# Image rounds with 96 rows or columns of the array in four small matmuls

### What does this kernel compute?

```python
attn = softmax(einsum('bqd,bkd->bqk', Q, K) * scale)          # 8 heads of 16, over 272 tokens
probs = softmax(xf @ Wr.T + br)
top2_prob, top2_idx = top_k(probs, 2)
comb = zeros((n, 8)).at[arange(n)[:, None], top2_idx].add(top2_prob)
h = gelu(einsum('nd,edh->enh', xf, W1) + b1, approximate=False)
o = einsum('enh,ehd->end', h, W2) + b2[:, None, :]
y = einsum('ne,end->nd', comb, o)
```

### Which lines change?

The operands of four kinds of matmul in the image rounds are widened to 96 with zeros. The maxima's stationary operand has 96 columns in place of 3, and their result 96 rows of PSUM, of which 3 are read as before. The gate transposes' stationary operand has 96 columns in place of 24. The gate broadcasts and the bias matmuls contract over 96 rows in place of 24. Five memsets at the start set the padded tiles to zero; the numbers written into them later are the same as before.

```diff
--- before.py
+++ after.py
@@ -48,6 +48,7 @@
 
 PARTS = 3
 GATES = PARTS * E1
+WIDE = 96
 LAST = 2 * E1
 GROUPS = ((0, 0, 3), (3 * DH, 1, 2), (5 * DH, 2, 1))
 BLOCKS = 6 * DH
@@ -111,12 +112,12 @@
         w2_s = sb("w2_s", [128, E1, 2, D])
         b2_s = sb("b2_s", [GATES, D])
         b2_left = sb("b2_left", [GATES, D])
-        b2_h = sb("b2_h", [GATES, PARTS, D], bf16)
+        b2_h = sb("b2_h", [WIDE, PARTS, D], bf16)
         wp_s = sb("wp_s", [128, 3 * D + H])
         ident_s = sb("ident_s", [128, 128])
         tri_s = sb("tri_s", [128, E1, E1])
         erow_s = sb("erow_s", [GATES, E1, 128])
-        erow_h = sb("erow_h", [GATES, E1, 128], bf16)
+        erow_h = sb("erow_h", [WIDE, E1, 128], bf16)
         pos_s = sb("pos_s", [128, LX])
         mean_w = sb("mean_w", [128, 128])
         ones_s = sb("ones_s", [128, 128])
@@ -149,7 +150,7 @@
         vaug = sb("vaug", [RT, H, 3, DH + 1])
         nmx = sb("nmx", [RT, 2, 3])
         nleft = sb("nleft", [RT, 3])
-        nparts = sb("nparts", [RT, 2, 3, PARTS], bf16)
+        nparts = sb("nparts", [RT, 2, 3, WIDE], bf16)
         pT = sb("pT", [RT, H, 3, L])
         ctxu = sb("ctxu", [CTX_ROWS, 2, L])
         cfm = sb("cfm", [128, L])
@@ -166,8 +167,9 @@
         rank = sb("rank", [RT, 3, E1])
         comb = sb("comb", [RT, 3, E1])
         comb_left = sb("comb_left", [RT, 3, E1])
-        comb_parts = sb("comb_parts", [RT, 3, PARTS, E1], bf16)
-        combT = sb("combT", [GATES, 2, L], bf16)
+        comb_wide = sb("comb_wide", [RT, 3, WIDE], bf16)
+        comb_parts = comb_wide[:, :, 0:GATES].rearrange("p t (c e) -> p t c e", c=PARTS)
+        combT = sb("combT", [WIDE, 2, L], bf16)
         gl = sb("gl", [128, 2, 2, L])
         hs = sb("hs", [128, E1, 2, L])
         h2 = sb("h2", [128, L])
@@ -277,7 +279,7 @@
         loads = [(tokw_s, tok_w), (vec_s, vecs), (wqkv_s, wqkv), (wo_s, wo), (wr_s, wr), (br_s, br), (w1_s, w1),
                  (w2_s, w2), (b2_s, b2), (wp_s, wp), (ident_s, ident), (tri_s, tri), (erow_s, expert_rows),
                  (pos_s, pos)]
-        NSET = 9
+        NSET = 14
 
         block = ctx.enter_context(nc.Block())
 
@@ -474,7 +476,7 @@
                     else:
                         pe.wait_ge(proj_out, (i - 3) * 3)
                     for t, s in TILES:
-                        last = mm(P[0:GATES, 6, s:s + RT], comb_parts[:, t, :, :].rearrange("p c e -> p (c e)"),
+                        last = mm(P[0:WIDE, 6, s:s + RT], comb_wide[:, t, :],
                                   ident_h[0:RT, 0:RT], start=True, stop=True)
                     last.then_inc(comb_tr, 1)
                 elif k == 12 and ends:
@@ -600,7 +602,7 @@
                 if h:
                     pe.wait_ge(max_row, b * H + h)
                 for t, (k0, nk) in enumerate(KT):
-                    last = mm(P[0:PARTS, 5, k0:k0 + nk], nparts[0:nk, h % 2, t, :], ident_h[0:nk, 0:nk],
+                    last = mm(P[0:WIDE, 5, k0:k0 + nk], nparts[0:nk, h % 2, t, :], ident_h[0:nk, 0:nk],
                               start=True, stop=True)
                 last.then_inc(max_tr, 1)
 
@@ -863,7 +865,7 @@
                     deviation(ln_y, slice(0, 1))
                 elif k == 10 and there(i - 2):
                     act.wait_ge(comb_tr, i - 1)
-                    A(combT[:, p, :], P[0:GATES, 6, 0:L], ACT.Copy).then_inc(combT_ready, 1)
+                    A(combT[0:GATES, p, :], P[0:GATES, 6, 0:L], ACT.Copy).then_inc(combT_ready, 1)
 
             def take(b, t, f):
 
@@ -1154,17 +1156,19 @@
             V.memset(eps_s[:, :], 1e-5).then_inc(consts_set, 1)
             V.memset(mhalf_s[:, :], -0.5).then_inc(consts_set, 1)
             V.memset(ks[BLOCKS:ROWS, :, :, :], 1.0).then_inc(consts_set, 1)
+            for wide in (erow_h[:, :, :], b2_h[:, :, :], combT[:, :, :], nparts[:, :, :, :], comb_wide[:, :, :]):
+                V.memset(wide, 0.0).then_inc(consts_set, 1)
             V.memset(vd[:, :, :], 1.0).then_inc(consts_set, 1)
             V.memset(P[:, :, :], 0.0).then_inc(consts_set, 1)
             dve.wait_ge(consts_in, 16 * len(loads))
-            dve.wait_ge(consts_set, 7)
-            V.tensor_copy(erow_h[:, :, :], erow_s[:, :, :])
+            dve.wait_ge(consts_set, 12)
+            V.tensor_copy(erow_h[0:GATES, :, :], erow_s[:, :, :])
             b2_chain = Chain(dve, b2_step, PARTS)
-            b2_chain.link(V.tensor_copy(b2_h[:, 0, :], b2_s[:, :]))
-            b2_chain.link(V.tensor_tensor(b2_left[:, :], b2_s[:, :], b2_h[:, 0, :], ALU.subtract))
-            b2_chain.link(V.tensor_copy(b2_h[:, 1, :], b2_left[:, :]))
+            b2_chain.link(V.tensor_copy(b2_h[0:GATES, 0, :], b2_s[:, :]))
+            b2_chain.link(V.tensor_tensor(b2_left[:, :], b2_s[:, :], b2_h[0:GATES, 0, :], ALU.subtract))
+            b2_chain.link(V.tensor_copy(b2_h[0:GATES, 1, :], b2_left[:, :]))
             b2_chain.end()
-            V.tensor_tensor(b2_h[:, 2, :], b2_left[:, :], b2_h[:, 1, :], ALU.subtract)
+            V.tensor_tensor(b2_h[0:GATES, 2, :], b2_left[:, :], b2_h[0:GATES, 1, :], ALU.subtract)
             V.tensor_copy(ident_h[:, :], ident_s[:, :]).then_inc(consts_set, 1)
             V.tensor_scalar(pos_s[:, 1:LX], pos_s[:, 1:LX], vec("tok_b"), None, ALU.add).then_inc(pos_ready, 1)
             V.tensor_scalar(h0[:, :, 0:1], pos_s[:, 0:1].unsqueeze(1).to_broadcast([128, 2, 1]), vec("cls"), None,
```

### What does the profiler show before the change?

One profiled execution on the slowest core, in us unless ns is written; L12 is line 12 of the kernel. 1 busy time (PEld: TensorE's weight loads), 2 busy tenths in 40 slices (PEclk: granted clock), 3 DMA queues, 4 the chain that ended last, 5 costly groups with the idle time before them and its releaser, 6 DMA issues. The chain is left out here.

```text
span 4776.3 us, 135635 instructions
## 1 busy us (share of the span) xinstructions
PE 4273.0 (89%) x50498; PEld 3248.0 (68%) x50498; DVE 2877.3 (60%) x5179; ACT 2280.3 (48%) x4908; POOL 1883.9 (39%) x3632
## 2 busy tenths in 40 slices
PE   6999999999999999999999999849899899996666
PEld 4666666666666666666666666638788888886555
DVE  3566666666666666666666666546567567664555
ACT  2455555555555555555555555423333333332333
POOL 3355555555555555555555555422122122110000
PEclk7899999999999999999999999955555555556666
DMA  6546465555646464655556464142232232211221
GB/s 91 63 69 84 68 83 69 82 71 79 81 68 86 66 85 68 82 69 82 70 80 79 70 85 62 40 110 51 60 70 55 60 73 52 67 36 54 70 65 57
DMA packets 724089, 336.24 MB, mean 70 GB/s; under 512 B 570332, under 2 KB 663604, under 8 KB 723404
## 3 DMA queue, kind: packets, MB, share of 16 engines
q1 hardware_dynamic: 723788, 331.75, 44.2%
HBM read 197.34 MB, written 134.25 MB: 69 GB/s over the span
## 5 line engine op out<-in xcount | busy, mean ns | idle before, releaser
L1144 DVE TENSOR_TENSOR hs<-gl,P 128x544 f32<-128x544 f32 x512 | 368.2, 719 | 530.7 <-PE P L655 530.7
L1113 DVE TENSOR_REDUCE nmx<-P 91x3 f32<-91x816 f32 x512 | 512.5, 1001 | 213.0 <-PE P L530 205.6
L566 PE MATMUL P<-x,w_s 128*128 128x272 f32 x2048 | 584.2, 408 | 0.0
L573 PE MATMUL P<-hs,w_s 128*128 128x272 f32 x2048 | 579.9, 407 | 0.0
L911 ACT ACTIVATE gl<-P,vec_s 128x272 f32<-128x272 f32 x1024 | 436.7, 482 | 252.1 <-PE P L566 249.3
L1554 POOL TENSOR_TENSOR gram<-gram,mask_s 128x512 f32<-128x512 f32 x136 | 184.9, 1360 | 825.6 <-ACT gram L1479 825.6
L930 ACT ACTIVATE pT<-P 91x816 f32<-91x816 f32 x512 | 433.3, 846 | 81.0 <-PE P L545 50.6
L680 POOL TENSOR_TENSOR nparts<-nmx,ones_s 91x3 bf16<-91x3 f32 x512 | 102.2, 200 | 911.3 <-DVE nmx L1113 833.2
L566 PEld LDWEIGHTS P<-x,w_s 128*128 128x128 f32 x2048 | 359.3, 190 | 109.2 <-issue 28.0
L573 PEld LDWEIGHTS P<-hs,w_s 128*128 128x128 f32 x2048 | 350.2, 190 | 55.8 <-issue 14.3
L1613 DVE TENSOR_TENSOR inv<-inv,tmp 128x62 f32<-128x62 f32 (+15 forms) x527 | 344.1, 653 | 19.9 <-DVE tmp L1611 1.9
(11 more groups left out here) (201 smaller groups left out, 8592.2 us busy)
## 6 DMA issues: line engine op xcount, KB each, us to landing
kin<-feat_d SPq DMA_DIRECT2D x68, 768.0 KB, 8.8
feat_d<-feat SPq DMA_DIRECT2D x128, 318.5 KB
xb<-in_x SPq DMA_DIRECT2D x64, 429.0 KB, 8.1
qk_d<-parts SPq DMA_DIRECT2D x512, 51.0 KB, 7.0
feat_d<-feat SPq DMA_DIRECT2D x64, 315.0 KB
qs<-qk_d SPq DMA_DIRECT2D x64, 204.0 KB, 4.5
ks<-qk_d SPq DMA_DIRECT2D x64, 204.0 KB, 4.7
rd<-read_d SPq DMA_DIRECT2D x192, 45.5 KB
```

Source lines behind the costliest of these rows:

```text
L566: last = mm(P[:, 2 * (e % 2) + k, 0:L], w1_s[:, e, k * D:(k + 1) * D], x2[:, p, :], start=True, stop=True)
L573: last = mm(P[:, 7, 0:L], w2_s[:, e, k, :], hs[:, e, k, :], start=False, stop=(e == E1 - 1 and k == 1))
L1113: V.tensor_reduce(nmx[:, h % 2, :], P[0:RT, 0:2, 0:3 * HALF].rearrange("p a (t c) -> p t a c", t=3), AX.XY, ALU.max, negate=True).then_inc ...
L1144: V.tensor_tensor(hs[:, e, :, :], gl[:, e % 2, :, :], P[:, 4 + e % 2, 0:L].unsqueeze(1).to_broadcast([128, 2, L]), ALU.mult)\
```

### How long did it take before?

| quantity | value |
| --- | --- |
| median of 3 runs | 4772.27 us (4768.89 to 4775.56) |
| profiled execution, time | 4778.1 us |
| its span in the trace | 4776.3 us |
| mean granted TensorE clock | 0.844 |
| TensorE matmul busy | 4273.0 us (89%) |
| TensorE weight load busy | 3248.0 us (68%) |
| VectorE busy | 2877.3 us (60%) |
| ScalarE busy | 2280.3 us (48%) |
| GpSimd busy | 1883.9 us (39%) |

### What was expected?

The prediction took TensorE to bound the image rounds at full clock. Exposed loads of 5 us, 4 us off for an earlier clock and 1 us of zero fills made plus 2 us: 4774 us, between 4757 and 4792.

### What happened to the run time?

Run time went down by 3.0%.

With the operands widened the kernel takes 4631.98 us (4620.61 to 4634.63) against 4770.58 us (4768.6 to 4775.56) before: a ratio of 0.9703, with a 95% interval of 0.9685 to 0.9722, or 138.6 us less. The profiled execution spans 4629.1 us in place of 4776.3.

What follows compares the result with a forecast made beforehand.

Steps and rivals of the forecast that it cites:

- TensorE bounds the image rounds at full clock: Image rounds, 1400 to 2600 us: TensorE busy 1151.55 of 1200 us at granted clock 1.00, no higher clock to win.
- the added rows of the broadcasts and biases change nothing: Gate broadcasts and bias matmuls: 128 columns loaded before and after, so 72 more rows should cost nothing.
- the maxima's longer load is the price of their columns: Maxima and gate transposes: loads about 40 ns longer, mostly hidden; at most 23 us exposed, 5 us taken.
- the clock may come up sooner in the first rounds: First 240 us: added rows and columns may lift the clock a little sooner; 4 us taken off.
- strongest way to a faster kernel: First rounds: full clock some 20 us earlier, loads hidden, about 4758 us; faster overall had chance 0.25.
- the 20 us that it names: First rounds: how much earlier fuller matmuls would bring the full clock, in the case ending at about 4758 us.
- the zero fills cost about 1 us: Kernel start: zero fills lie beside the constant loads and cost about 1 us.

### Why was the prediction wrong?

The main cause of the outcome: in this kernel a matmul that used 24 rows or 3 columns of the array did not overlap its neighbours that use over 64. Its weight load waited for the matmul ahead (the load path stood idle for 0.36 us before a broadcast's load), and the load of the matmul behind waited for it (that matmul came 0.21 us after the broadcast's start in place of 0.12). Widened past 64, it overlaps like the rest: with all four kinds of matmul at 72 the kernel took 153 us less than the kernel before, run beside it at 4785.06 us, and with all four at 64 it took 20 us more. A round of the image part went from 46.95 to 44.67 us, and the kernel from 4770.58 to 4631.98 us, at the same granted clock of 1.00.

- **That TensorE bounds the image rounds at full clock: right.** That is why most of the saved gaps became time. Not all did: TensorE's waits for VectorE grew, to 0.8 us a round for `diag` in place of 0.4 and to 0.5 us for `xn`. The granted clock from 1400 to 2600 us is 1.00 before and after.
- **That the added rows of the broadcasts and biases change nothing: wrong, and this is the step that failed.** The prediction asked what a wider operand adds to the instruction, and there it was right, since a broadcast takes 285 ns with 24 rows and 281 with 96. It did not ask what the narrow operand did to the instructions around it. It put these rows at nothing; with the rows of broadcasts and biases alone widened the kernel gained 113 us of 4785.06, or 2.35%. Before, from one broadcast to the next took 1.33 us in a stretch where it is 1.04 now.
- **That the maxima's longer load is the price of their columns: the size was right, the sign wrong.** The load grew from 82 to 124 ns, as forecast from the 121 ns of a 91-column load. But the load now runs beneath other matmuls, and the one behind the maxima starts 0.13 us after them in place of 0.21. With the columns of maxima and gate transposes alone widened the kernel gained 35 us, where the prediction had a loss of 5. The price appears where the overlap is still missing: with 64 columns and 64 rows the kernel took 4805.46 us against 4785.06.
- **That the clock may come up sooner in the first rounds: not where the gain came from.** The first 240 us have a mean granted clock of 0.82 before and 0.81 after. The first bias matmul starts at 174.5 us in place of 182.3, so at most 7.8 us were won ahead of it, saved gaps included. The prediction's strongest way to a faster kernel, 4758 us, was built on this and so had the wrong mechanism and a tenth of the gain (14 of 138.6 us). Nor do the 14 us come out of the 20 us that it names: at the 0.30 of the clock that was lost between 60 and 120 us, 20 us are worth 6.
- **That the zero fills cost about 1 us:** no run measured this alone. VectorE was busy for 11.80 us of the first 20 in place of 10.37, with five more instructions.

The trace before already held the sign. A broadcast streams as many columns as a bias matmul, and three of those took 0.52 us where one takes 274 ns, so they follow one another after 0.12 us; yet the matmul behind a broadcast came 0.21 us after it. And the load path stood idle for 77.5 us ahead of 200 broadcast loads, 0.39 us each, against 42.9 us ahead of 800 loads of the up projections:

```profile
L655 PEld LDWEIGHTS P<-combT,erow_h 24*128 24x128 bf16 x200 | 18.1, 91 | 77.5 <-issue 35.8 <-DVE hs L1144 32.7 <-ACT ctxu L900 9.0
...
L566 PEld LDWEIGHTS P<-x,w_s 128*128 128x128 f32 x800 | 140.0, 190 | 42.9 <-issue 11.3 <-ACT gl L911 4.2
```

With 96 rows it is 15.4 us ahead of 216 broadcast loads. The busy time of TensorE, 1151.55 us of 1200, hid these gaps: a broadcast counts as busy for 0.28 us, whether the next matmul starts 0.21 or 0.12 us after it.

It is a change of the used size that costs, not smallness: gate transposes of 24 columns behind value matmuls of 17 started 1.39 us after these, and with 64, 72 or 96 columns 1.50 us after them. Three bias matmuls in a row of 24 rows each kept their 0.12 us. The Trainium skill, in the page "TensorEngine Tiling (Array Packing)", section "Tiling Modes", says that changing the tiling mode drains TensorE, and lists modes of 32, 64 and 128 rows and columns. If the used size of an operand decides the mode, which no run here shows by itself, the trace agrees with that rule: leaving a broadcast of 24 rows cost 0.09 us and leaving 17 columns 0.11, the step from 17 columns to 24 did not cost this, and there is no gain at 64 and all of it at 72.

Rows and columns both have their edge between 64 and 72, and the traces show them apart. The broadcasts use 128 columns in every kernel: with 64 rows the load path stood idle for 0.36 us before their loads, with 72 it did not. The maxima use 91 or 90 rows in every kernel: with 64 columns the next matmul started 0.24 us after them, with 72 after 0.13. Left open: where between 64 and 72 the edge lies, and what inside the array makes the load wait; the traces show only that it does.

### What carries over to other kernels?

Where TensorE is the bound and its stream is one of large matmuls, a small matmul between them costs more than its own row says: look at the weight loads, and whether one starts ahead of its matmul or together with it after an idle gap. If it starts together, pad the operand with zeros past 64 rows and columns (72 was as good as 96 here, and 64 was worse than 3 and 24), or put the small ones next to one another. Padding pays nothing where the neighbours are as narrow: from the value matmuls of 17 columns over the gate transposes and maxima to the score matmuls it took 1.73 us with 24 and 3 columns, and 1.80 us with 96 in both.

### What did the hardware show that was not expected?

Zeros that add no information made a kernel 3% faster, with no instruction much shorter. The effect is a step: at 64 rows and columns 20 us lost, at 72 a gain of 153 us. And a weight load's length hardly depends on its rows (91 ns with 24 rows and 97 ns with 96, for 128 columns), while its start does: after 0.36 us of idle load path with 24 and 64 rows, mostly with none at 72 and 96.
